# Looking up three of four gathers of a later tile ahead of the turn two tiles back, in a recommender tower on one Trainium2 core

## Chip, cores and metric

One core of one Trainium2 chip runs the whole program. The metric is the device time of one execution in microseconds (us), the median of several runs. The outputs are compared with a float32 reference.

## What is computed

For each of 2048 batch rows, eight embedding rows of 1024 numbers are taken from eight tables by index. Fields 2 and 3 go through a two-layer network with tanh; pairs of fields go through a two-layer "and" network (pairs 0,1 and 2,3) and an "or" network (pair 4,5); fields 6 and 7 are added as they are. The mean of the five summands, with 16 dense features, goes through a small network to one number per batch row:

```python
t = tanh(relu(x_not @ Wn1 + bn1) @ Wn2 + bn2)          # fields 2, 3
pair(v, W1, b1, W2, b2) = relu(v @ W1 + b1) @ W2 + b2   # and: (0,1), (2,3); or: (4,5)
z = (and_out.sum + or_out.sum + e6 + e7) / 5
h = relu([z, dense] @ W_top1 + b_top1); h = relu(h @ W_top2 + b_top2); y = h @ W_top3
```

## The kernel before

Since indices repeat, the kernel first computes on the tables, not on the batch: the fields' halves of each pair's first layer are applied to every row of tables 0 to 5 and stored in DRAM as `half[f]` (the first 1130 us or so). The second layers Wa2 and Wo2 are folded with W_top1. What then remains for a batch row is gathering, adding, relu, and one product with 512 columns. That last part is where the change lies.

**The last part.** The batch is cut into 4 chunks (`c`) of 512 rows, each chunk into 4 tiles of 128 rows, and each chunk has three sources: REMAINING (fields 6 and 7), OR (fields 4 and 5) and AND (fields 0 to 3). For each source and tile:

- GpSimd (POOL) issues indirect DMAs, one gather of 128 rows of 4 KB for each field (`lookup`, L621, the DMA itself at L626). A slot holds two gathered fields, `looked[slot][0]` and `looked[slot][1]` (shown as looked0 and looked0b in the trace for slot 0, "looked" in merged rows). There are four slots. REMAINING and OR use slot `tile`; an AND tile takes two slots, `2*tile % 4` for fields 0 and 1 and `(2*tile+1) % 4` for fields 2 and 3, so that AND tiles 0 and 2 share slots 0 and 1, and tiles 1 and 3 share slots 2 and 3.
- VectorE (DVE) adds the fields (`add_rows`, L1156, the add at L1167). For an AND tile it adds the second slot, whose sum ScalarE (ACT) rectifies (`relu_second`, L826, L830); then it adds the first slot, and a third instruction (L1176) rectifies that sum and adds the other. It signals `and_summed`.
- TensorE (PE) turns the 128x1024 sum by eight transposes into two PSUM banks (`turn`, L1327, L1345), waiting for the sum and for `turned_lo` of the turn before, since both use the same two banks. It signals `turned`.
- ACT copies the turned halves to the high part (`turn_hi`, L817, L823), and DVE subtracts it to get the low part (`turn_lo`, L1179; L1190, for OR L1187). This is the split that the three-pass product needs.
- `multiply` (L1349) runs 24 matmuls of 512 columns (L1228 to L1230), one m-block of 128 outputs at a time; each source has four blocks.

**Order.** No planner is at work; every engine's order is written out, and each engine runs its list strictly in order. PE's loop: for each source and m from 0 to 3, first the turn of tile m of the *following* source, then the multiply of block m of the present one. So the four AND tiles are turned between the four OR blocks. At OR block 1 of chunks 1 to 3 comes `top2` of the chunk before (L1380), at block 2 its `top3` (L1390); in chunk 0 there is nothing of these. ACT and DVE follow the same loop through a `turn_out` each (L853, L1194): ACT rectifies the sum of the *following* tile (AND only), then copies the present turn; DVE adds the rows of the *following* tile, then splits the present turn. `turn_after` (L377) tells which tile follows.

POOL's list for a chunk (`chunk`, L636): four REMAINING tiles, four OR tiles, four AND tiles, each lookup behind the wait that frees its slot. For AND tiles 2 and 3 the first slot waits for the turn of AND tile 0 or 1 (which reads `looked[slot][0]`), and the second slot for `and_summed` of that tile.

Of the kernel before, what the change touches and what calls it, by code (L numbers as in the profile page):

```python
# [24 lines left out]
NOTS, ANDS, ORS = [2, 3], [0, 1, 2, 3], [4, 5]  # L25
# [18 lines left out]
TILES = CHUNK // P  # L44
# [157 lines left out]
def table_path(nc, first_loads, t):  # L202

    with ExitStack() as ctx:
# [154 lines left out]
        and_summed = sem("and_summed")  # L359
        turned = sem("turned")  # L360
# [11 lines left out]
        REMAINING, OR, AND = range(SOURCES)  # L372
# [7 lines left out]
        def exists(c, *_):  # L380
            return c < CHUNKS
# [16 lines left out]
        def set_quarter(s, row, col, h):  # L398

            b = (2 + s) * KB + col * HALF_KB + 2 * h  # L400
            return t["w_blocks"][b:b + 2, :, row * HALF_KB:(row + 1) * HALF_KB, :].rearrange("b p k c -> p b k c")

        def quarter(ap):
            return ap.rearrange("p (b k c) -> p b k c", b=2, k=HALF_KB)
# [38 lines left out]
        with nc.Block() as block:  # L443
# [129 lines left out]
            @block.gpsimd  # L573
            def _(pool):
                pool.memset(identity[:], 0.0).then_inc(identity_ready, 1)
                pool.wait_ge(identity_ready, 1)
                pool.affine_select(out=identity[:], in_=identity[:], compare_op=ALU.not_equal, fill=1.0,
                                   base=0, pattern=[[-1, P]], channel_multiplier=1).then_inc(identity_ready, 1)

                def weight_sums(s, h):  # L580

                    job = 2 * s + h
                    b11, b12, b21, b22 = [part[:] for part in parts]
                    if job:
                        pool.wait_ge(sums_stored, 64 * job)
                    for part, (row, col) in ((b11, (0, 0)), (b12, (0, 1)), (b21, (1, 0)), (b22, (1, 1))):
                        pool.dma_start(quarter(part), set_quarter(s, row, col, h)).then_inc(parts_landed, 16)
                    pool.wait_ge(parts_landed, 64 * (job + 1))
                    pool.tensor_tensor(b11, b12, b11, ALU.subtract).then_inc(sums_made, 1)
                    pool.wait_ge(sums_made, 4 * job + 1)  # L590
                    pool.tensor_tensor(b12, b22, b12, ALU.subtract).then_inc(sums_made, 1)
                    pool.wait_ge(sums_made, 4 * job + 2)
                    pool.tensor_tensor(b22, b22, b11, ALU.subtract).then_inc(sums_made, 1)
                    pool.wait_ge(sums_made, 4 * job + 3)
                    pool.tensor_tensor(b21, b21, b22, ALU.subtract).then_inc(sums_made, 1)
                    pool.wait_ge(sums_made, 4 * job + 4)
                    for i, part in ((0, b11), (1, b22), (2, b12), (3, b21)):
                        pool.dma_start(sums_t[s, i, h], part).then_inc(sums_stored, 16)

                pool.wait_ge(x_split, 2)  # L600
                for s in range(SETS):
                    for h in range(2):
                        weight_sums(s, h)

                def store(u, result):
                    unit = HALF_UNITS[u]
                    place = PLACE[u][result]
                    side, tile = {"C11": (0, 0), "C12": (1, 0), "C21": (0, 1), "C22": (1, 1)}[result]
                    at = unit.k * COLS + tile * ROWS
                    pool.wait_ge(done[result], u + 1)  # L610
                    pool.dma_start(half[unit.field][at:at + ROWS, side * WIDE:(side + 1) * WIDE],  # L611
                                 out_ring[0:ROWS, place, :]).then_inc(half_stored[place], 16)

                for u in range(UNITS):
                    store(u, "C11")
                    store(u, "C22")
                    store(u, "C21")
                    store(u, "C12")
                pool.wait_ge(consts_landed, 16 * 2)

                def lookup(slot, c, tile, fields):  # L621
                    pool.sem_inc(slot_taken, 1)
                    for j, f in enumerate(fields):
                        index = ids_now[:, c % 2, tile * FIELDS + f:tile * FIELDS + f + 1]
                        src = t["tables"][f] if f in REMAINING_FIELDS else half[f]
                        pool.indirect_dma_start(  # L626
                            out=looked[slot][j], out_offset=None, in_=src,
                            in_offset=bass.IndirectOffsetOnAxis(ap=index.bitcast(U32), axis=0),
                            bounds_check=src.shape[0] - 1, oob_is_err=False,
                        ).then_inc(looked_up[slot], 16)  # L630

                def halves_stored():
                    for place in range(OUT_PLACES):
                        pool.wait_ge(half_stored[place], 16 * STORES[place])

                def chunk(c):  # L636
                    pool.tensor_copy(ids_now[:, c % 2, :], ids[:, c, :]).then_inc(ids_ready, 1)
                    pool.wait_ge(ids_ready, c + 1)
                    turned_at = lambda source, tile: PER_CHUNK * c + source * TILES * 2 + 2 * (tile + 1)
                    for tile in range(TILES):  # L640

                        if c and tile % 2 == 0:
                            pool.wait_ge(turned, turned_at(AND, 2 + tile // 2) - PER_CHUNK)
                        elif c:
                            pool.wait_ge(and_summed, 4 * (c - 1) + 2 + tile // 2 + 1)
                        elif tile == 0:

                            pool.wait_ge(products, PRODUCTS * UNITS)
                            halves_stored()
                        elif tile == 3:  # L650

                            pool.wait_ge(fold_x_split, FOLD_UNITS)
                        lookup(tile, c, tile, REMAINING_FIELDS)
                    for tile in range(TILES):
                        pool.wait_ge(turned, turned_at(REMAINING, tile))
                        lookup(tile, c, tile, ORS)
                    for tile in range(TILES):
                        for second, fields in enumerate((ANDS[0:2], ANDS[2:4])):
                            slot = (2 * tile + second) % 4
                            if tile < 2:  # L660
                                pool.wait_ge(turned, turned_at(OR, slot))
                            elif second:
                                pool.wait_ge(and_summed, 4 * c + tile - 2 + 1)
                            else:
                                pool.wait_ge(turned, turned_at(AND, tile - 2))
                            lookup(slot, c, tile, fields)
                for c in range(CHUNKS):
                    chunk(c)

            @block.scalar  # L670
            def _(act):
# [145 lines left out]
                def turn_hi(c, source, tile):  # L817
                    func = ACT.Relu if source == OR else ACT.Copy
                    x_hi = top_x[(SOURCES * c + source) % 2][0]
                    for h in range(2):  # L820
                        n = PER_CHUNK * c + (source * TILES + tile) * 2 + h
                        act.wait_ge(turned, n + 1)
                        act.activation(x_hi[:, 4 * h:4 * h + 4, tile * P:(tile + 1) * P],  # L823
                                       bank[4 + h][:].rearrange("p (b c) -> p b c", b=4), func).then_inc(turned_hi, 1)
# [28 lines left out]
                def turn_out(c, source, tile):  # L853

                    following = turn_after(c, source, tile)
                    if exists(*following) and following[1] == AND:
                        relu_second(following[0], following[2])
                    turn_hi(c, source, tile)

                for tile in range(TILES):  # L860
                    if tile % 2 == 0:
# [17 lines left out]
            def _(dve):  # L879
# [314 lines left out]
                def turn_out(c, source, tile):  # L1194

                    following = turn_after(c, source, tile)
                    if exists(*following):
                        add_rows(*following)
                    turn_lo(c, source, tile)

                add_rows(0, REMAINING, 1)
                for tile in range(TILES):
# [548 lines left out]
```

## Time and profile before

| | us |
|---|---|
| median of 3 runs (lowest to highest) | 1514.35 (1513.69 to 1516.45) |
| the profiled execution's own time | 1518.03 |
| its span, first to last instruction | 1516.4 |
| TensorE busy in the span | 1461.8 (96%) |
| mean granted TensorE clock | 0.988 of full |

The span is what the profile's rows are timed in; the profiled execution's own time is 1.6 us longer than its span. Busy time is the union of an engine's instructions; matmuls are pipelined, so rows of matmuls overlap.

### The profile page before, as it was taken

The numbers are of one execution on the slowest core, as the hardware profiler recorded it, in microseconds if no ns is written. First come the engines' busy times: TensorE is split into PE (matmuls) and PEld (weight loads), VectorE is DVE, ScalarE is ACT, GpSimd is POOL, SyncE is SP. The second block draws the span as 40 slices with busy tenths as digits, with TensorE's granted clock in tenths as the row PEclk, the third lists the DMA queues.
The fourth block names the chain that finished last, engine by engine and source line by source line (L and its number), as shares of the span: only waits on it lengthen the run. The fifth ranks groups of instructions, "written<-read, shape, count | busy, mean of one in ns | idle before, by whom it ended". The sixth has DMA issues, their size and how long they took to land.

```text
span 1516.4 us, 16071 instructions
## 1 busy us (share of the span) xinstructions
PE 1461.8 (96%) x6416; PEld 1169.5 (77%) x6416; DVE 692.3 (46%) x862; ACT 360.2 (24%) x544; POOL 341.0 (22%) x350
## 2 busy tenths in 40 slices
PE   6999999999998998998999999999999899999998
PEld 5888888888886777776777777777877777787775
DVE  4321142111236686585666765554445534445340
ACT  3111121111232253242222432221112222222221
POOL 2644544200000110100111101102004434435320
PEclk9999999999999999999999999999999999999999
DMA  8777677432353465354333644333426645657440
GB/s 298 279 254 256 214 268 268 157 102 82 112 158 101 152 236 164 109 213 145 107 109 109 222 148 137 103 108 122 148 103 204 230 152 195 197 156 250 139 152 1
DMA packets 82630, 252.51 MB, mean 167 GB/s; under 512 B 9336, under 2 KB 29944, under 8 KB 81528
## 3 DMA queue, kind: packets, MB, share of 16 engines
q0 software_dynamic: 36928, 130.38, 27.1%
q1 hardware_dynamic: 23432, 99.97, 18.4%
q10 hardware_dynamic: 22192, 21.10, 4.2%
q8 instruction: 52, 0.85, 0.2%
q14 instruction: 26, 0.21, 0.0%
HBM read 184.45 MB, written 66.96 MB: 166 GB/s over the span
## 4 chain that ended last, share of the span: by engine, by line
PE 86%; DVE 7%; DMA 4%; issue 1%; POOL 1%; ACT 0%; SPq 0%; POOLq 0%; DVEq 0%; ACTq 0%
PE bank L1228 27%; PE bank L1229 27%; PE bank L1230 27%; PE bank L1345 3%; DVE w_slot L975 2%; DMA looked1b<-half,ids_now 2%; PE bank L1380 1%; DMA x_new<-x_pieces_in 1%; DVE x_ring L915 1%; DVE looked L1167 1%; PE bank L1390 0%; DMA x_first<-x_pieces_in 0%; DMA x_new<-tanh_t 0%; POOL looked L626 0%; POOL looked0b L626 0%
## 5 line engine op out<-in xcount | busy, mean ns | idle before, releaser
L1228 PE MATMUL bank<-w_slot,x_ring 128*125 128x512 f32 (+1 forms) x940 | 375.8, 400 | 22.0 <-DVE out_ring L931 11.4
L1229 PE MATMUL bank<-w_slot,x_ring 128*125 128x512 f32 (+1 forms) x940 | 374.8, 399 | 0.0
L1230 PE MATMUL bank<-w_slot,x_ring 128*125 128x512 f32 (+1 forms) x940 | 373.4, 397 | 0.0
L1228 PEld LDWEIGHTS bank<-w_slot,x_ring 128*125 128x125 f32 (+1 forms) x940 | 177.0, 188 | 71.5 <-issue 19.6
L611 POOL DMA_DIRECT2D half<-out_ring x116 | 62.6, 540 | 716.1 <-DVE out_ring L938 296.9
L1228 PE MATMUL bank<-x_ring,w_slot 128*128 128x500 f32 (+2 forms) x520 | 204.6, 394 | 13.1 <-DVE w_slot L412 13.1
L1230 PEld LDWEIGHTS bank<-w_slot,x_ring 128*125 128x125 f32 (+1 forms) x940 | 177.0, 188 | 44.7
L1229 PEld LDWEIGHTS bank<-w_slot,x_ring 128*125 128x125 f32 (+1 forms) x940 | 176.9, 188 | 43.3
L1228 PE MATMUL bank<-w_slot,w_slot 128*128 128x500 f32 (+1 forms) x512 | 202.4, 395 | 0.1
L1230 PE MATMUL bank<-x_ring,w_slot 128*128 128x500 f32 (+2 forms) x520 | 202.4, 389 | 0.0
L1229 PE MATMUL bank<-x_ring,w_slot 128*128 128x500 f32 (+2 forms) x520 | 202.0, 388 | 0.0
L1230 PE MATMUL bank<-w_slot,w_slot 128*128 128x500 f32 (+1 forms) x512 | 200.8, 392 | 0.0
L707 ACT ACTIVATE x_ring<-x_new 128x500 fp32r<-128x500 f32 x203 | 120.4, 619 | 311.3 <-PE bank L1230 113.1
L915 DVE TENSOR_TENSOR x_ring<-x_new,x_ring 128x500 fp32r<-128x500 f32 x203 | 130.9, 671 | 59.4 <-ACT x_ring L707 59.3
L689 ACT ACTIVATE out_ring<-bank,columns 128x500 f32<-128x500 f32 x80 | 54.3, 678 | 339.0 <-PE bank L1230 338.1
L1229 PE MATMUL bank<-w_slot,w_slot 128*128 128x500 f32 x320 | 124.4, 389 | 0.0
L1228 PEld LDWEIGHTS bank<-x_ring,w_slot 128*128 128x128 f32 x520 | 99.0, 190 | 32.7 <-DVE w_slot L412 13.1
L1229 PEld LDWEIGHTS bank<-x_ring,w_slot 128*128 128x128 f32 x520 | 99.1, 191 | 20.3 <-issue 0.5
L1230 PEld LDWEIGHTS bank<-x_ring,w_slot 128*128 128x128 f32 x520 | 98.7, 190 | 20.3
L1230 PEld LDWEIGHTS bank<-w_slot,w_slot 128*128 128x128 f32 x512 | 96.7, 189 | 21.1
L1228 PEld LDWEIGHTS bank<-w_slot,w_slot 128*128 128x128 f32 x512 | 96.7, 189 | 20.3 <-issue 0.5
L626 POOL DMA_INDIRECT looked<-half,ids_now x48 | 50.8, 1059 | 148.9 <-PE bank L1345 139.3
(98 smaller groups left out, 1346.0 us busy)
## 6 DMA issues: line engine op xcount, KB each, us to landing
half<-out_ring POOLq DMA_DIRECT2D x116, 250.0 KB, 2.7
x_new<-x_pieces_in SPq DMA_DIRECT2D x27, 1000.0 KB, 5.5
w_part<-w_blocks_in POOLq DMA_DIRECT2D x32, 512.0 KB, 7.4
sums_t<-w_part POOLq DMA_DIRECT2D x32, 512.0 KB, 4.9
w_raw<-w_blocks_in SPq DMA_DIRECT2D x28, 512.0 KB, 7.4
w_slot_raw<-sums_t SPq DMA_DIRECT2D x22, 512.0 KB, 7.9
hidden_t<-out_ring ACTq DMA_DIRECT2D x40, 250.0 KB, 4.2
x_new<-hidden_t SPq DMA_DIRECT2D x10, 1000.0 KB, 6.1
```

The source lines that it names most:

```text
L611: pool.dma_start(half[unit.field][at:at + ROWS, side * WIDE:(side + 1) * WIDE], out_ring[0:ROWS, place, :]).then_inc(half_stored[place], 16)
L626: pool.indirect_dma_start(out=looked[slot][j], out_offset=None, in_=src, in_offset=bass.IndirectOffsetOnAxis(ap=index.bitcast(U32), axis=0 ...
L689: act.activation(out_ring[:, ring, 0:2 * COLS], bank[ring][:, 0:2 * COLS], func, bias=columns[:, col + j:col + j + 1]).then_inc(not_evacua ...
L707: act.activation(operand(i)[0], raw_operand[o], ACT.Copy).then_inc(operand_rounded, 1)
L915: dve.tensor_tensor(lo, raw_operand[o], hi, ALU.subtract).then_inc(operand_split, 1)
L975: dve.tensor_tensor(lo, quarter(raw_half_weights(o, h)), hi, ALU.subtract).then_inc(placed_split, 1)
L1167: op = dve.tensor_tensor(a, a, b, ALU.add)
L1228: pe.matmul(out, s_hi, m_hi, start=start, stop=False, skip_group_check=goes_on)
L1229: pe.matmul(out, s_hi, m_lo, start=False, stop=False, skip_group_check=goes_on)
L1230: return pe.matmul(out, s_lo, m_hi, start=False, stop=stop, skip_group_check=goes_on)
L1345: last = pe.transpose(bank[4 + h][:, b * P:(b + 1) * P], looked[slot][0][:, kb * P:(kb + 1) * P], identity[:])
L1380: last = pe.matmul(bank[6 + m][:], wt2[:, kb, m * P:(m + 1) * P], top_ring[kb % 2], start=(kb == 0), stop=(kb == M1 - 1))
```

## The change

POOL's lookups of AND tiles 2 and 3 are reordered: after one wait for `and_summed` of the tile two back come the two gathers of the second slot and field 1's gather of the first slot, which go to places that only the adds have read; then the wait for that tile's turn, and then field 0's gather. On ACT and DVE, where the following tile is AND tile 2 or 3, the present turn is copied and split before the following tile's rows are rectified and added; everywhere else the order stays.

```diff
-                def lookup(slot, c, tile, fields):
+                def lookup(slot, c, tile, fields, which=(0, 1)):
                     pool.sem_inc(slot_taken, 1)
-                    for j, f in enumerate(fields):
+                    for j in which:
+                        f = fields[j]
...
-                    for tile in range(TILES):
-                        for second, fields in enumerate((ANDS[0:2], ANDS[2:4])):
-                            slot = (2 * tile + second) % 4
-                            if tile < 2:
-                                pool.wait_ge(turned, turned_at(OR, slot))
-                            elif second:
-                                pool.wait_ge(and_summed, 4 * c + tile - 2 + 1)
-                            else:
-                                pool.wait_ge(turned, turned_at(AND, tile - 2))
+                    for tile in range(2):
+                        for slot, fields in ((2 * tile, ANDS[0:2]), (2 * tile + 1, ANDS[2:4])):
+                            pool.wait_ge(turned, turned_at(OR, slot))
                             lookup(slot, c, tile, fields)
+                    for tile in range(2, TILES):
+                        pool.wait_ge(and_summed, 4 * c + tile - 2 + 1)
+                        lookup((2 * tile + 1) % 4, c, tile, ANDS[2:4])
+                        lookup((2 * tile) % 4, c, tile, ANDS[0:2], (1,))
+                        pool.wait_ge(turned, turned_at(AND, tile - 2))
+                        lookup((2 * tile) % 4, c, tile, ANDS[0:2], (0,))
...
                 def turn_out(c, source, tile):
 
                     following = turn_after(c, source, tile)
-                    if exists(*following) and following[1] == AND:
+                    late = following[1] == AND and following[2] >= 2
+                    if exists(*following) and following[1] == AND and not late:
                         relu_second(following[0], following[2])
                     turn_hi(c, source, tile)
+                    if late:
+                        relu_second(following[0], following[2])
...
                 def turn_out(c, source, tile):
 
                     following = turn_after(c, source, tile)
-                    if exists(*following):
+                    late = following[1] == AND and following[2] >= 2
+                    if exists(*following) and not late:
                         add_rows(*following)
                     turn_lo(c, source, tile)
+                    if late:
+                        add_rows(*following)
```

## Rows read from the trace of the kernel before

**Rows 1.** The profile's first part, and the chain that ended last, by engine
```profile
PE 1461.8 (96%) x6416; PEld 1169.5 (77%) x6416; DVE 692.3 (46%) x862; ACT 360.2 (24%) x544; POOL 341.0 (22%) x350
...
PE 86%; DVE 7%; DMA 4%; issue 1%; POOL 1%; ACT 0%; SPq 0%; POOLq 0%; DVEq 0%; ACTq 0%
```

**Rows 2.** Waits of PE's weight loads, last part: us in total, times, longest
```profile
PEld bank L1345 <- DVE looked L1176: 13.4, 4, 5.2
```

**Rows 3.** PE by stretches, start to start of turns: us, busy (x), clock, DMA share, GB/s
```profile
1176.93:1183.29 6.36, 6.36 (x33) 1.00 0.32 95
1183.29:1194.61 11.32, 6.50 (x33) 0.96 0.92 329
1194.61:1203.76 9.15, 9.15 (x32) 0.68 0.45 135
1224.73:1232.90 8.17, 8.17 (x37) 1.00 0.45 128
1274.26:1284.62 10.36, 8.32 (x38) 1.00 0.95 342
1284.62:1294.66 10.04, 10.04 (x37) 0.83 0.56 178
1365.04:1375.12 10.08, 8.35 (x37) 1.00 0.89 304
1375.12:1383.49 8.37, 8.37 (x36) 1.00 0.63 205
1454.02:1464.37 10.35, 8.30 (x38) 1.00 0.94 323
1464.37:1472.84 8.47, 8.47 (x36) 1.00 0.08 30
```

**Rows 4.** PE's timeline, chunk 0: start us, us, instruction [idle before <- releaser]
```profile
1163.52 1.03 PE L1345 MATMUL bank<-identity,looked 128*128 128x128 f32 x8
...
1194.61 1.94 PE L1345 MATMUL bank<-identity,looked 128*128 128x128 f32 x8 [4.82 <-DVE top_low L1190]
```

**Rows 5.** POOL's timeline, chunk 0, gathers of AND tiles 1 and 2
```profile
1172.11 1.00 POOL L626 DMA_INDIRECT looked<-half,ids_now  x1 [4.04 <-PE bank L1345]
1173.41 0.99 POOL L626 DMA_INDIRECT looked3b<-half,ids_now  x1 [0.30 <-issue]
1178.81 2.00 POOL L626 DMA_INDIRECT looked<-half,ids_now  x1 [4.41 <-PE bank L1345]
...
1183.72 1.00 POOL L626 DMA_INDIRECT looked1b<-half,ids_now  x1 [0.30 <-issue]
```

**Rows 6.** DVE's timeline, chunk 0
```profile
1164.79 1.29 DVE L1187 SCALAR_TENSOR_TENSOR x_ring<-bank,x_ring 128x512 fp32r<-128x512 f32 x2 [4.08 <-ACT x_ring L823]
...
1168.40 1.23 DVE L1176 SCALAR_TENSOR_TENSOR looked<-looked,looked 128x1024 f32<-128x1024 f32 x1
...
1178.72 1.23 DVE L1167 TENSOR_TENSOR looked<-looked,looked3b 128x1024 f32<-128x1024 f32 x1 [5.94 <-DMA looked3b<-half,ids_now]
...
1182.30 1.27 DVE L1190 TENSOR_TENSOR top_low<-bank,w_slot 128x512 fp32r<-128x512 f32 x2
1190.22 1.23 DVE L1167 TENSOR_TENSOR looked<-looked,looked1b 128x1024 f32<-128x1024 f32 x1 [6.65 <-DMA looked1b<-half,ids_now]
...
1193.78 1.28 DVE L1190 TENSOR_TENSOR top_low<-bank,w_slot 128x512 fp32r<-128x512 f32 x2
```

**Rows 7.** ACT's timeline, chunk 0, copies of the turns of AND tiles 0 and 1
```profile
1180.95 1.06 ACT L823 ACTIVATE w_slot<-bank 128x512 fp32r<-128x512 f32 x2
...
1192.44 1.06 ACT L823 ACTIVATE w_slot<-bank 128x512 fp32r<-128x512 f32 x2
```

**Rows 8.** DMA issues at 1173.4, 1361.7 and 1183.7: count, us from issue to landing
```profile
looked3b<-half,ids_now POOLq DMA_INDIRECT x1, 5.3
...
looked0b<-half,ids_now POOLq DMA_INDIRECT x1, 5.4
...
looked1b<-half,ids_now POOLq DMA_INDIRECT x1, 6.5
```

## Prediction

> **What bounds the kernel now.** I read the profile's first part and the chain of waits first: PE is busy 96% of the span and holds 86% of the chain [rows 1], so the kernel is bound by PE, and another engine matters only where it makes PE stop. Next come the waits of PE's two queues in the last part: the weight loads of the turns waited 13.4 us in four places, once per chunk, the longest 5.2 us, for the instruction that finishes an AND sum [rows 2]. Then I cut PE's timeline from the start of one turn to the start of the next [rows 3]. The reader should see a beat. A turn and a multiply take 6.36 us (first row, from AND tile 0's turn to AND tile 1's in chunk 0); with a top2 between, 8.17 us (fourth row); with a top3, 8.37 us (eighth row). From AND tile 1's turn to AND tile 2's the four chunks show 11.32, 10.36, 10.08 and 10.35 us, with only 6.50, 8.32, 8.35 and 8.30 us of it busy: PE stands still there. From tile 2's turn to tile 3's they show 9.15, 10.04, 8.37 and 8.47. In the first two of these PE is busy throughout, but the granted clock is 0.68 and 0.83: after the stall the array runs for a while at 1.2 instead of 2.4 GHz. In chunks 2 and 3 the clock stays at 1.00 after a similar stall.
>
> **Where the stall comes from.** Follow chunk 0. The first gather of AND tile 2 is issued at 1178.81, after AND tile 0's turn; four gathers are issued one behind the other and the last starts at 1183.72 [rows 5]. It lands 6.5 us later [rows 8], at 1190.22, where DVE begins to add [rows 6]. DVE had the split of AND tile 1's turn queued behind this add, and ACT the copy behind the rectifying; so that turn, ended at about 1184.3, is copied only at 1192.44 [rows 7] and split at 1193.78 [rows 6], and PE starts the turn of tile 2 at 1194.61 after 4.82 us idle [rows 4]. Two things thus end late together: the last gather, and a split behind it in two queues. The change takes up both.
>
> **Part 1, POOL.** Nothing is added or removed but a few semaphore increments on POOL: four gathers per tile stay four. Three of tile 2's gathers move ahead of the wait for the turn. Their new wait, the sum of AND tile 0, is over at 1168.40 + 1.23 = 1169.6 [rows 6], while POOL is busy with tile 1's gathers until 1173.41 + 0.99 = 1174.4 [rows 5]; so they start there, 1.3 us apart (1172.11 to 1173.41), and are out by 1178.3. The fourth starts where today's first does, 1178.81. Behind that wait in POOL's queue stands only the rest of the chunk's list. The last landing moves from 1190.2 to 1178.81 + 5.3 (what a gather next to another takes [rows 8]) = 1184.1, or, if that first issue is stretched by 1.0 and it lands as late as 6.5, 1186.3. DVE needs it for its second add, see below, at 1186.9. So in no chunk is the gather of tile 2 last any more.
>
> **A rule weighed.** That fourth gather is issued beside DVE's adds and takes 2.00 us on POOL, where the one at 1172.11 takes 1.00 [rows 5]; the adds, the finishing instruction and the split run from 1178.72 to 1183.57 [rows 6]. So DVE costs it 1.0 us, not the 4.8 us of the whole run. The Trainium skill, page "SBUF — State Buffer", section "SBUF: two separate sides", describes an exclusive lock between VectorE and GpSimd in which the loser fully blocks for the whole instruction. If it held POOL through the whole run of DVE instructions, the landing would be 1183.57 + 5.3 = 1188.9, about 2 us late in chunk 0 alone, and the gain 2 us smaller; by the row it is nothing. I take the row.
>
> **Part 2, ACT and DVE.** For AND tile 1's turn (start T) the copy no longer waits for the gathers. The undisturbed rhythm is that of the turn at T = 1163.52 [rows 4]: the split starts at T + 1.27, the two adds and the finishing instruction follow, and it ends at 1168.40 + 1.23 = T + 6.11; the second add starts one add earlier, at T + 3.6 [rows 6]. That is exactly the order split, then adds, which the change gives to tiles 2 and 3. PE starts about 0.2 us after its releaser (first half of the split at 1193.78 done near 1194.4, turn at 1194.61 [rows 4, 6]). So tile 2's turn can start at T + 6.3, with a weight load ahead of it up to T + 6.5. PE's own beat brings it there at T + 6.36 in chunk 0 and T + 8.17 and more in the others. Chunk 0: 0 to 0.15 us of stall, twice (tiles 2 and 3); I take 0.1 in all. Chunks 1 to 3: none, with 1.7 us to spare, which also covers late gathers. For T = 1183.29 the second add is at 1186.9, the need used above.
>
> **Tile 3 in chunk 0.** Three gathers wait for AND tile 1's sum, ready about 1182.4, and take until 1186.4; the fourth lands 5.3 to 6.5 later, stretched or not, at 1191.7 to 1193.9; the need is 1183.29 + 6.36 + 3.6 = 1193.25. Cost 0 to 0.65 us; I take 0, the nearer end being the plain duration.
>
> **What is late next: AND tile 1.** Its own order is unchanged. Its last gather, issued at 1173.41, lands at 1178.7, its sum is ready about 1182.4 and the first half of tile 0's split near 1182.95 [rows 6], after the copy at 1180.95 [rows 7]; PE starts at 1183.29, on its beat [rows 3]. There is only some 0.15 us to spare, and now three more gathers are issued right behind. What that does to it the trace does not show directly. A second gather with none behind it took 5.3, one with two more behind it 5.4 (chunk 2), and a fourth of four 6.5 [rows 8]. So the bounds are 0 and 1.2 us a chunk. I take 0.1, the near row, which the slack mostly absorbs: 0.2 us in all four chunks. A gain from here is excluded, since PE is on its beat.
>
> **The sum.** Excess over the beat between turns [rows 3]: chunk 0, 11.32 - 6.36 = 4.96 and 9.15 - 6.36 = 2.79 (the clock); chunk 1, 10.36 - 8.17 = 2.19 and 10.04 - 8.37 = 1.67 (the clock again); chunk 2, 10.08 - 8.17 = 1.91; chunk 3, 10.35 - 8.17 = 2.18 and 8.47 - 8.37 = 0.10. Together 15.8 us. Left over: 0.1 in chunk 0 and 0.2 at tile 1. The gain is 15.5 us. PE goes on without a stop behind each AND stage and is the chain to the end, so all of it reaches the end. The profiled execution took 1518.03 us; it becomes 1502.5. It stood 3.7 us above the median of the runs; for the median I take the same gain, 1514.35 - 15.5 = 1498.9, rounded to 1499.
>
> **The rivals.**
>
> *The early gathers hold up tile 1 a little.* The three gathers that now follow tile 1's share its DMA engines, and its last one lands 1.2 us later (6.5 against 5.3). PE then stalls 1.2 - 0.15, about 1.05 us, in each chunk: 4.2 us, and the time is 1503. For it: the DMA share is 0.92 and the rate 329 GB/s where four or more gathers are under way, against 0.32 and 95 GB/s where one pair is [rows 3]. Against it: 5.4 against 5.3.
>
> *Slower than before: they hold it up fully.* If gathers in flight were served side by side, tile 1's last would end with the third of the early ones, 3 x 1.3 = 3.9 us later. PE would stall 3.75 us in each chunk before tile 1's turn, 15.0 us, and a stall of that size brings the lower clock behind it, 2.79 us in chunk 0 and 1.67 in each other at the prices seen, 7.8 us. The net is 22.8 - 15.5 = 7.3 us slower, 1522. It decides from a delay of about 2.1 us a chunk with the clock lost, 4 us without. The rows of 5.3 and 5.4 speak plainly against it [rows 8].
>
> *The clock is not the stall's.* The low clock in chunks 1 and 0 might come whatever the stall does. Against: the two stretches before them are at 0.96 and 1.00, and chunks 2 and 3 show none [rows 3]. Then 4.46 us of the gain stay out: 1503.
>
> *It does not do what it says.* The early gathers go early only if the new wait is over. In chunk 0 it is, by 4.8 us. If it were not, or if the DMA queue were simply full (0.92 in the stall), the last gather would still land where it does: 1514, no change.
>
> **How the numbers follow.** The forecast, 1497 to 1501, has 0.75; each of the two cases at 1503 has 0.07, the case of no change 0.05, the slow one 0.06. A difference of 0.2%, 3 us, is about what a measurement of this kernel can tell from none. Faster by more than that: 0.75 + 0.14 = 0.89; the same 0.05; slower 0.06. The range is to take in the unknown terms: at the low end 1499 less the 0.3 left over and about 2 for runs that differ by that among themselves; at the high end both bounds, 4.2 at tile 1 and 0.65 at tile 3, with 1.5 for the scatter: 1497 to 1505.
>
> **What the changed profile would show.** Turn to turn in the AND stage 6.4, 6.4, 6.4 us in chunk 0 and 6.4, 8.2, 8.4 in the others, all at clock 1.00. On POOL five gathers in a row, a short wait, then one, in place of two and eight. ACT's copy 0.6 us after the start of tile 1's turn instead of 9. PE's wait for the finished sum nearly gone. Wrong would be: a stall before AND tile 1's turn, with tile 1's last gather landing later than 5.4 us; a stall of over 0.5 us before tile 2 in chunks 1 to 3; or clock under 1.00 with no stall ahead of it.

## The result, and the profile after

| | before | after |
|---|---|---|
| median, lowest to highest | 1514.02 (1508.52 to 1516.45), 4 runs | 1494.51 (1493.89 to 1500.77), 4 runs |
| the profiled execution's own time, span | 1518.03, 1516.4 | 1500.77, 1499.1 |
| PE busy | 1461.8 (96%) | 1454.2 (97%) |
| mean granted clock | 0.988 | 0.992 |

The ratio is 0.9885, 95% interval 0.9848 to 0.9923. The median fell by 19.5 us where 15.5 was forecast, to 1494.5, below the range of 1497 to 1505. The one profiled execution came to 1500.77 where 1502.5 was forecast for it. Of the 17.3 us between the two profiled executions, 16.0 lie in the last part, as the rows below show. Before the cause of the gap to the range, the stage itself.

PE of the changed kernel, cut from the start of one turn to the start of the next as in [rows 3] (us, busy (x), granted clock, DMA share, GB/s). The first three rows are chunk 0 from AND tile 0 on, the fourth is the plain beat with a top2, then come tiles 1 to 2 and 2 to 3 of chunks 1, 2 and 3:

```profile
1175.39:1181.75 6.36, 6.36 (x33) 1.00 0.94 346
1181.75:1188.08 6.33, 6.33 (x33) 1.00 0.69 231
1188.08:1194.44 6.36, 6.36 (x33) 1.00 0.68 213
1223.55:1231.72 8.17, 8.17 (x38) 1.00 0.43 130
1264.90:1273.06 8.16, 8.16 (x37) 1.00 0.80 265
1273.06:1281.41 8.35, 8.35 (x38) 1.00 0.54 165
1351.61:1359.78 8.17, 8.17 (x37) 1.00 0.73 235
1359.78:1368.03 8.25, 8.25 (x37) 1.00 0.62 194
1438.66:1446.93 8.27, 8.27 (x38) 1.00 0.73 238
1446.93:1455.29 8.36, 8.36 (x37) 1.00 0.09 37
```

Busy time equals the stretch in each row, every stretch is on the beat, and the clock is 1.00 throughout. The 11.32 and 9.15 us of chunk 0 have become 6.33 and 6.36. From AND tile 0's turn in chunk 0 to AND tile 3's in chunk 3, the stretch called "the last part" below, PE took 1472.84 - 1176.93 = 295.91 us before and 1455.29 - 1175.39 = 279.90 after, 16.0 us less.

POOL's timeline in chunk 0, against [rows 5]:

```profile
1170.57 1.00 POOL L627 DMA_INDIRECT looked<-half,ids_now  x1 [4.03 <-PE bank L1352]
1171.87 1.00 POOL L627 DMA_INDIRECT looked3b<-half,ids_now  x1 [0.30 <-issue]
1173.17 0.99 POOL L627 DMA_INDIRECT looked<-half,ids_now  x1 [0.31 <-issue]
1174.47 1.00 POOL L627 DMA_INDIRECT looked1b<-half,ids_now  x1 [0.30 <-issue]
1175.77 0.99 POOL L627 DMA_INDIRECT looked0b<-half,ids_now  x1 [0.30 <-issue]
1177.27 1.82 POOL L627 DMA_INDIRECT looked<-half,ids_now  x1 [0.51 <-issue]
```

Five gathers in a row, then the one that needs the turn. DVE and ACT, against [rows 6, 7]:

```profile
1177.00 1.22 DVE L1171 TENSOR_TENSOR looked<-looked,looked3b 128x1024 f32<-128x1024 f32 x1 [5.76 <-DMA looked3b<-half,ids_now]
...
1183.02 1.29 DVE L1194 TENSOR_TENSOR top_low<-bank,w_slot 128x512 fp32r<-128x512 f32 x2 [1.17 <-ACT w_slot L824]
1184.22 1.22 DVE L1171 TENSOR_TENSOR looked<-looked,looked1b 128x1024 f32<-128x1024 f32 x1
1185.35 1.22 DVE L1171 TENSOR_TENSOR looked<-looked,looked0b 128x1024 f32<-128x1024 f32 x1
1186.63 1.22 DVE L1180 SCALAR_TENSOR_TENSOR looked<-looked,looked 128x1024 f32<-128x1024 f32 x1
```

```profile
1182.38 1.09 ACT L824 ACTIVATE w_slot<-bank 128x512 fp32r<-128x512 f32 x2 [2.10 <-PE bank L1352]
```

AND tile 1's turn starts at T = 1181.75. The copy follows at T + 0.63, where before it came at T + 9.15; the split at T + 1.27; neither add shows a wait for a DMA; the sum is ready at 1187.85 = T + 6.10.

### The profile page after: what moved, and what is told of

The parts are those of the page before. It is cut to its first block, busy times and chain, and to the rows that moved or that the text cites. A ratio compares the mean times of both kernels' runs of the same rounds, so it can differ in the third digit from the quotient of the medians.

```text
span 1499.1 us, 16079 instructions
## 1 busy us (share of the span) xinstructions
PE 1454.2 (97%) x6416; PEld 1165.0 (78%) x6416; DVE 691.6 (46%) x862; ACT 361.5 (24%) x544; POOL 344.7 (23%) x350
## 4 chain that ended last, share of the span: by engine, by line
PE 91%; DVE 5%; DMA 2%; issue 1%; ACT 1%; SPq 0%; DVEq 0%; ACTq 0%
PE bank L1235 29%; PE bank L1236 28%; PE bank L1237 28%; PE bank L1352 3%; PE bank L1387 2%; DVE w_slot L979 2%; DMA x_new<-x_pieces_in 1%; DVE x_ring L919 1%; PE bank L1397 0%; DMA x_new<-tanh_t 0%; DMA x_first<-x_pieces_in 0%; DVE w_slot L410 0%; PE bank L1321 0%; PE bank L1368 0%; DVE x_new L911 0%
## 5 line engine op out<-in xcount | busy, mean ns | idle before, releaser
L1235 PEld LDWEIGHTS bank<-w_slot,x_ring 128*125 128x125 f32 (+1 forms) x940 | 176.5, 188 | 72.1 <-issue 19.5
L919 DVE TENSOR_TENSOR x_ring<-x_new,x_ring 128x500 fp32r<-128x500 f32 x203 | 131.0, 672 | 59.8 <-ACT x_ring L708 59.7
L897 DVE CAST w_slot<-x_new 128x2000 fp32r<-128x2000 f32 x10 | 14.9, 1494 | 153.7 <-PE bank L1237 105.0
```

The costliest lines, as they stand in the source:

```text
L897: dve.tensor_copy(hi, raw).then_inc(x_rounded, 1)
L919: dve.tensor_tensor(lo, raw_operand[o], hi, ALU.subtract).then_inc(operand_split, 1)
L1235: pe.matmul(out, s_hi, m_hi, start=start, stop=False, skip_group_check=goes_on)
```

## The experiments

e1 to e4 were timed on one chip, e5 to e8 on a second, e9 and e10 on a third, each beside the kernel before; every ratio below is to that kernel on the same chip. Lines are those of each run's own kernel file. In all, ten more executions were traced. What each trace gave:

| run | own time | a unit of the first stage | the last part |
|---|---|---|---|
| before | 1518.03 | 43.52 | 295.91 |
| e4, before again | 1514.34 | 43.52 | 295.48 |
| e3, order alone | 1512.93 | 43.52 | 291.25 |
| e7, tile 2's gathers alone | 1498.81 | 42.88 | 284.58 |
| after | 1500.77 | 43.52 | 279.90 |
| e1, after again | 1494.34 | 42.88 | 280.86 |
| e8, after again | 1502.88 | 43.52 | 281.27 |
| e10, after again | 1500.28 | 43.52 | 279.66 |
| e2, lookups alone | 1495.28 | 42.88 | 280.24 |
| e5, two early gathers | 1493.10 | 42.88 | 280.76 |
| e6, order from tile 1 | 1493.63 | 42.88 | 279.56 |
| e9, the same again | 1500.83 | 43.52 | 280.38 |

Times are in us. A unit is 192 matmuls of 500 columns in the first 450 us, the two layers with relu and tanh, far ahead of anything the change touches.

**e1 and e4: both kernels again.** No edit.

> The changed kernel as it is, timed beside the kernel before on one chip. Two theories of why the gain came out as 19.5 us between medians where 15.5 was forecast. Scatter: the AND stage gives 15 to 16 us in every run, and the other 4 us are between executions and chips; then the two timed side by side differ by 15 to 17 us, and the trace has the four spans from AND tile 1's turn to tile 3's at 12.7 us in chunk 0 and 16.3 to 16.6 in chunks 1 to 3. Dearer stall: in a usual execution the stall of before costs more than in the one traced (the low clock behind it in all four chunks, about 1.7 us each in chunks 2 and 3); then they differ by 18 to 20 us.

> The kernel before, once more. Scatter: ratio 1 within 0.2%, and in the trace the low clock behind the stall in chunks 0 and 1 as before, excess over the beat again 15 to 16.5 us. Dearer stall: low clock behind the stall in three or four chunks, excess 18 to 20 us.

The changed kernel came to 0.990 of before (0.9871 to 0.9929), which is 15 us; the kernel before against itself to 0.9992 (0.9971 to 1.0013). The last part is 14.6 us shorter (295.48 - 280.86). Scatter held, if at its lower edge of 15 us, and dearer stall fell: e4 shows low clock behind the stall in two chunks, as before, its excess over the beat is 15.5 us, and its last part is within 0.5 us of the other trace's. Where in the stage the clock is lost does vary: expected again in chunks 0 and 1, it came in chunks 0 and 2. Here are chunks 0 and 2 of e4, tiles 1 to 2 and 2 to 3:

```profile
1180.04:1191.07 11.03, 6.49 (x34) 0.97 0.93 328
1191.07:1198.76 7.69, 7.69 (x32) 0.82 0.34 92
1358.76:1370.10 11.34, 8.31 (x38) 1.00 0.89 318
1370.10:1380.05 9.95, 9.95 (x37) 0.83 0.48 154
```

Behind a stall of about the same length chunk 0 lost 1.3 us in place of 2.8, and chunk 2, at 1.00 in [rows 3], now lost 1.6.

The two executions of the changed kernel differ ahead of the last part. One unit of the first stage, PE alone, in the execution of 1500.77 us:

```profile
101.95:145.47 43.52, 43.52 (x193) 1.00 0.60 202
```

and in e1's, of 1494.34 us:

```profile
100.98:143.86 42.88, 42.88 (x193) 1.00 0.58 204
```

The work is the same, PE never idles, the granted clock is 1.00 in both, and yet a matmul comes every 226.7 ns in one and every 223.3 in the other. In these two the pace holds for the whole stage, so its end comes at 450.11 against 444.02 us: 6.1 of the 6.4 us between the two times. Behind that stage they run alike: from 500 to 1100 us a matmul of 512 columns comes every 232 ns in both.

**e2: the lookups alone.** POOL's part of the diff; `turn_out` on ACT and DVE as before.

> POOL's part alone; ACT and DVE keep the adds ahead of the split. Theory A (the late landing is the cause, and the order only carries it on): the last gather of tile 2 lands at about 1184 us of chunk 0 while DVE is at tile 1's sum until 1183.6, so both adds and the split are over by 1188.5, ahead of PE's beat of 1189.65: no stall, the whole gain, 15 to 16 us below before, the same as the full change within 0.7 us. Theory B (the order matters as much): the split still stands behind adds, and half or more of the stall is left in chunk 0 or in all, a gain of 8 to 12 us.

0.989 (0.9858 to 0.9921), last part 280.24: theory A. DVE in chunk 0 of e2, tile 1's turn at 1175.80:

```profile
1175.86 1.21 DVE L1168 TENSOR_TENSOR looked<-looked,looked1b 128x1024 f32<-128x1024 f32 x1
1177.31 1.23 DVE L1168 TENSOR_TENSOR looked<-looked,looked0b 128x1024 f32<-128x1024 f32 x1 [0.24 <-DMA looked<-half,ids_now]
1178.57 1.23 DVE L1177 SCALAR_TENSOR_TENSOR looked<-looked,looked 128x1024 f32<-128x1024 f32 x1
1179.71 1.28 DVE L1191 TENSOR_TENSOR top_low<-bank,w_slot 128x512 fp32r<-128x512 f32 x2
```

With the gathers there in time, adds and split in either order are over ahead of PE. The order is needed in one place only: tile 3 in chunk 0, where the split stood behind an add that waited for a gather and PE took 6.93 us in place of 6.36 from turn to turn.

**e3: the order alone.** The diff's two `turn_out`s; POOL as before.

> The order on ACT and DVE alone; POOL's lookups as before. Theory A: the last gather of tile 2 still lands near 1190.2, the adds end 3.65 us later, and only the half split of 0.55 to 0.65 us behind them goes: 0.6 us a chunk, 2.4 us, and up to 1.7 more if chunk 1 thereby keeps its clock: 1.5 to 4 us below before. Theory B: the turn's split done early frees half of the stall or more: 6 us or more below before.

0.997 (0.9942 to 0.9998), last part 291.25, 4.2 to 4.7 us shorter than the two traces of before: near A's upper end, 0.2 to 0.7 above it, and under B's 6. Chunk 0 and chunk 2, tiles 1 to 2 and 2 to 3:

```profile
1182.55:1191.28 8.73, 6.64 (x34) 1.00 0.90 306
1191.28:1199.31 8.03, 8.03 (x32) 0.79 0.73 237
1358.32:1368.73 10.41, 8.38 (x38) 1.00 0.91 320
1368.73:1378.61 9.88, 9.88 (x36) 0.83 0.64 208
```

The stall and the low clock behind it remain. Chunk 0 gained more than its 0.6 us, because in this execution the first gather behind the turn took 1.00 us, not 2.00, and the fourth landed in 5.7, not 6.5: 1.8 us of luck. POOL and DVE side by side show where the 1.00 comes from:

```profile
1177.94 1.00 POOL L627 DMA_INDIRECT looked<-half,ids_now  x1 [4.41 <-PE bank L1352]
```

```profile
1178.12 1.23 DVE L1171 TENSOR_TENSOR looked<-looked,looked3b 128x1024 f32<-128x1024 f32 x1 [6.21 <-DMA looked3b<-half,ids_now]
```

Here the add began 0.18 us after the gather; in the trace of before it began at 1178.72, 0.09 us ahead of the gather at 1178.81 [rows 5, 6]. The two parts of the change do not add up: the lookups bring the whole gain alone, the order under a third of it.

**e5: two early gathers.**

```diff
                         lookup((2 * tile + 1) % 4, c, tile, ANDS[2:4])
-                        lookup((2 * tile) % 4, c, tile, ANDS[0:2], (1,))
                         pool.wait_ge(turned, turned_at(AND, tile - 2))
-                        lookup((2 * tile) % 4, c, tile, ANDS[0:2], (0,))
+                        lookup((2 * tile) % 4, c, tile, ANDS[0:2])
```

> The change with two gathers ahead of the turn in place of three: field 1's goes behind it, next to field 0's. If the last landing is what counts, by the rows two are enough: the last gather then starts 1.3 to 2.3 us later and lands near T + 2.7 us in chunk 0 (T is the start of AND tile 1's turn), where the second add needs it at T + 3.6. So turn to turn 6.36 and 6.4 us in chunk 0 and 8.2 and 8.3 in the others as with three, the same time as the change within 1 us. If three are needed, 1 us or more of stall comes back in chunk 0 and the last part is 1 to 3 us longer.

Last part 280.76, chunk 0 at 6.45 and 6.47 us; 0.990 (0.9866 to 0.9933). Two are enough, as the rows said. Chunk 0 is 0.2 us longer than in the profile after, but the change itself took 6.43 and 6.61 us there in e8, so nothing shows that the third gather buys anything.

**e7: tile 2's gathers alone.** The loop over tiles 2 and 3 is left for tile 2; tile 3 gets back its old waits and order.

```diff
-                    for tile in range(2, TILES):
+                    for tile in range(2, 3):
...
+                    pool.wait_ge(turned, turned_at(AND, 1))
+                    lookup(2, c, 3, ANDS[0:2])
+                    pool.wait_ge(and_summed, 4 * c + 1 + 1)
+                    lookup(3, c, 3, ANDS[2:4])
```

> Only AND tile 2's gathers go early; tile 3's wait as before. By the step from the rows: in chunk 0 tile 3's last gather lands 12 to 13 us after tile 1's turn, the adds take 3.65 more, PE can start tile 3's turn at 16 to 17 where its beat is 12.7, so a stall of 3.4 to 4.4 us comes in there, with 1.3 to 2.8 us of low clock behind it; chunks 1 to 3, whose beat is 16.5, lose 0 to 0.6 each. In all 5 to 8 us longer in the last part than the change, nearly all of it in chunk 0. If tile 3's early gathers were idle (its stall in before was only what tile 2's passed on), the time is the change's within 1 us.

0.9907 (0.9872 to 0.9941); last part 284.58, 4.7 us longer than in the profile after, all in chunk 0. PE from tile 2 to 3 and from there to the next turn, and the first two stretches of chunk 1:

```profile
1181.51:1190.89 9.38, 6.51 (x34) 1.00 0.94 328
1190.89:1198.91 8.02, 8.02 (x32) 0.79 0.64 201
1263.04:1271.33 8.29, 8.29 (x38) 1.00 0.54 155
1271.33:1279.67 8.34, 8.34 (x37) 1.00 0.80 263
```

The stall is 9.38 - 6.36 = 3.0 us, less than the 3.4 to 4.4 expected, and the low clock behind it 8.02 - 6.36 = 1.7; so the whole, 4.7, is just under the expected 5 to 8. A stall put in at another place brings the low clock with it there; chunk 0 without it is at 1.00. Chunks 1 to 3 lost 0 to 0.15. So of the change's 16 us, tile 3's early gathers are worth about 4.7, all in chunk 0, where no top2 or top3 lengthens the beat. Before, tile 2's late turn had covered for them.

**e8 and e10: the change again. e6 and e9: the order from tile 1 on.** In both `turn_out`s:

```diff
-                    late = following[1] == AND and following[2] >= 2
+                    late = following[1] == AND and following[2] >= 1
```

> The changed kernel again, beside the three variants. Executions traced so far show two paces in the first 450 us: the first stage's 192 matmuls of a unit take 43.5 us in four of them and 42.9 in two, some 6 us in all, and the run times fall into groups near 1494 and 1501. If that pace is what moved the medians, this trace shows one of the two values and nothing between, and its own time is 1494 to 1496 with the quick pace and 1500 to 1502 with the slow one, the last part from AND tile 0's first turn to the last AND turn being 280 to 281 us in either. If the spread is in the last part, that stretch differs by several us.

> The change, with copy and split ahead of the adds for AND tile 1 too. In one of eight chunks traced with the changed lookups, tile 1's last gather took 6.6 us to land in place of 5.1 to 5.6, and PE stood still 1.06 us before tile 1's turn. If the slack there is what is short, the new order lets the gather be 0.7 us later without loss: at 5.3 nothing changes (6.36 and 6.44 us from tile 0's turn to tile 1's), at 6.6 the stall is 0.5 instead of 1.06. So the same time as the change within 0.5 us. A rival: the adds now start behind the split, at 1.2 us after their gather landed instead of at once, and PE waits for the sum 0.1 to 0.7 us in every chunk: up to 3 us slower than the change.

> The change with copy and split ahead of the adds for tile 1 too, again, to see whether the better last part (279.6 us against 279.9 to 281.3 with the change as it is) holds, and what the order does where tile 1's last gather of chunk 3 lands late. Slack theory: with a landing of 6.6 or more in chunk 3 the stretch from tile 0's turn to tile 1's is 6.9 to 7.1 us, not 7.5; with 5.7 or less it is 6.45. The last part 279.5 to 280.4 us, and the run times those of the change within 1 us. Rival, that the order costs where nothing is late: 6.5 us or more in chunks 0 to 2.

> The changed kernel once more on the same chip. Pace of the first stage 43.5 or 42.9 us a unit and nothing between, own time near 1501 or 1494 accordingly; chunk 3's tile 1 waits about 1.1 us if its last gather takes 6.6 us, as in two of three traces so far, and not otherwise; last part 280 to 281.3 us.

The unit in the table came out as one of the same two values in all four, and in all twelve traces: 43.52 seven times, 42.88 five times, nothing between. But a pace is not fixed for an execution. e9 began at the quick one and went over to the slow one at 58 us. Here are 96 matmuls of 500 columns on either side, PE alone:

```profile
20.60:42.04 21.44, 21.44 (x98) 1.00 0.90 335
58.46:80.22 21.76, 21.76 (x98) 1.00 0.64 227
```

That is 223.3 and 226.7 ns a matmul, both at clock 1.00. Between them stands the only uneven place in e9's stage: one weight load started 0.44 us after the one ahead of it in place of 0.22, and the next two matmuls came after 255 and 308 ns. Ten of the other traces have no such place from 21 us to the end of the stage and kept their pace; the kernel before has one at 58 us too, with 465 and 301 ns, and was slow on both sides.

The own times follow the pace: the changed kernel and its near variants take 1493.1 to 1495.3 with the quick pace, 1500.3 to 1502.9 with the slow one, and all have 279.6 to 281.3 us in the last part. (e8's 1502.88 and e10's last part, 279.66, lie just outside the bands that were expected for them.) Most of those 1.7 us is chunk 3. Landing of AND tile 1's last gather in chunk 3, first in e1, then in e8 (us from issue to landing):

```profile
looked3b<-half,ids_now POOLq DMA_INDIRECT x1, 6.6
```

```profile
looked3b<-half,ids_now POOLq DMA_INDIRECT x1, 6.7
```

and PE before tile 1's turn, in e1 and in e8:

```profile
1432.31 0.63 PE L1352 MATMUL bank<-identity,looked 128*128 128x128 f32 x4 [0.91 <-DVE x_ring L1194]
```

```profile
1440.63 0.63 PE L1352 MATMUL bank<-identity,looked 128*128 128x128 f32 x4 [0.98 <-DVE x_ring L1194]
```

From tile 0's turn to tile 1's it took 7.51 and 7.58 us in chunk 3, against 6.44 to 6.65 in the other traces with early gathers, e9 apart. With the gathers not followed by others (before, e4, e3) this landing took 5.0 to 5.6 us in all twelve chunks; followed by early ones, 5.1 to 5.7, but for three 6.6 or 6.7, all in chunk 3. e9 had one of them, 6.7, and with its order lost 6.97 - 6.44 = 0.5 us where the change lost 1.1, within the 6.9 to 7.1 us that the slack theory gave. The order costs nothing where nothing is late (6.36 and 6.44 in the others). In the run times e6 (0.9878, 0.9844 to 0.9911) and e9 (0.9907, 0.9873 to 0.9942) cannot be told from the change beside them, e8 (0.9872, 0.9835 to 0.9909) and e10 (0.9903, 0.9869 to 0.9936).

## Why the prediction was right or wrong

**Where the stall comes from, and parts 1 and 2: right.** The last landing was the cause (e2 has the whole gain), and the split behind the adds only passed it on (e3). Each stretch came out as forecast: 6.33 and 6.36 for 6.4, 8.16 to 8.27 for 8.2, 8.25 to 8.36 for 8.4. The adds ended at T + 6.10 for T + 6.11. The 0.1 us left in chunk 0 did not appear in three of the four traces of the change. In e8 0.3 us were left: a gather for tile 3 took 1.90 us instead of 1.0, the next one landed at 1192.85, after DVE's first add was done, and tile 3's turn came 6.61 us after tile 2's. Most of it is tile 3's term, put at 0 with 0.65 as its bound.

**A rule weighed: right in its price, wrong in how the rule was read.** The fourth gather took 1.82 us, as the row of 2.00 said, and it cost nothing in chunk 0: that stretch is 6.33 us, on the beat, and not 2 us longer. But the 2 us came from holding POOL through a whole run of DVE instructions, and the rule does not say that. The Trainium skill's page "SBUF — State Buffer", section "SBUF: two separate sides", gives the lock to whichever starts first, for one whole instruction. The traces agree. The add at 1177.00 ended at 1178.22, and the gather, issued at 1177.27, ended 0.87 us later. Over all twelve traces, 421 gathers of the last part were issued while an add of gathered rows was running; 411 of them ended 0.86 to 0.90 us after that add did, and so took up to 2.05 us, and the ten others took 1.00, the add having begun less than 0.02 us ahead of them. Where DVE was reading the PSUM banks at the issue (481 gathers), or had nothing running for more than another 0.13 us (583), the gather took 1.0 to 1.1 us, even when an add began right behind it, as in e3.

**What is late next: right in kind.** It is AND tile 1. I took 0.2 us for four chunks; the traces of the change show 0 to 0.2 in two, and 1.1 in two (e1 and e8), all in chunk 3. That is the first rival, price 1.05, in one chunk of four and in two of four traces. A stall there with a landing later than 5.4 us was also one of the prediction's own signs of being wrong, and it came. The rival of gathers served side by side, and with it "slower than before", fell: three gathers behind did not delay the landing by 3.9 us but by 0 to 0.3, at most by 1.3.

**The sum: right.** 15.5 us were forecast, 16.0 measured in the last part of the two profiled executions, and 14.2 to 16.3 over the two traces of before and four of the change. That the low clock goes with the stall was the right reading; e7 moved the two together, and the rival that it comes whatever the stall does fell with it.

**From the sum to the median: wrong.** The step that failed is "for the median I take the same gain", with "1.5 for the scatter" and "about 2 for runs that differ by that among themselves". Executions of this kernel do not scatter by 1.5 us around a median. The first stage has two paces 6 us apart, and of the changed kernel's first four executions three were near 1494 and one, the one traced, at 1500.77 with the slow pace. The three were not traced; by their times, 1493.9 to 1494.8, they had the quick pace (1494.34 in e1), and so the median showed it. The three of before that I had seen spanned 2.8 us and told nothing of it. How far a median of four falls to one side is chance. Over all executions timed, 22 of the change have the mean 1497.5 us and the median 1497.7 (ten at 1489.6 to 1494.8, twelve at 1496.7 to 1502.9); 61 of the kernel before have 1512.8 and 1513.6 (1503.0 to 1520.8). The difference is 15.3 of means and 15.9 of medians, where 15.5 was forecast, and the time for the median, 1499, is 1.3 us from it. The range should have taken in both paces. The 18 us between the fastest and the slowest execution of before are more than the 6 us of the paces: its mean granted clock, where it is on record (57 executions), ran from 0.986 to 0.993, and the seven at 0.987 took 1517.4 us on average, the ten at 0.991 1510.5. Three times within 0.2% of each other do not bound what a fourth can do.

What sets the pace is open. The traces of the change show it both ways (slow in after, e8 and e10, quick in e1), so it is no property of the code; both traces of the kernel before are slow, so that its quick pace is only inferred from the spread of its times. In eleven traces one pace holds from the first unit to the end of the stage; e9's changed at a short break in the stream of weight loads, though the kernel before had such a break and kept its pace. The two units above do not differ in PE's stalls (none), in the clock or in the DMA rate (within 1%). VectorE's work beside them does differ: over six units it was busy 57.5 to 59.7 us in the seven slow traces and 60.1 to 66.3 in the five quick ones. Which of the two is cause and which effect, or whether either is, no run here shows. It wasn't tried to run that stage by itself.

## What to carry to other kernels

Where a buffer is read twice, first by an add and later by a transpose, the halves come free at different times; waiting for each one's own last reader took three of four gathers off the path, and here two would have done. Cut the bound engine's timeline into beats and sum the excess over the undisturbed beat: that priced the gain within 0.5 us for the profiled pair, and within 1.3 us for the farthest pair of traces, low clock included. Then don't put the median of three runs as the zero: look at a stretch the change cannot touch, and compare kernels by the stretch that it does touch.

## What was not expected of the hardware

TensorE at full granted clock streamed the same matmuls of 500 columns every 223.3 or 226.7 ns. Eleven of twelve traces kept one pace for the whole stage, and e9 went from the quick to the slow one at a break of a quarter of a us. The low clock behind a stall is not fixed by the stall's length: stalls of 1.6 to 5 us cost from 0 to 2.8 us, and the same chunk lost 1.3 in one execution and 2.8 in another. A gather that is issued while a VectorE add of two gathered rows is running ends 0.86 to 0.90 us after that add (411 of 421 cases), and keeps GpSimd for up to 2.05 us in place of 1.0; issued ahead of the add, or beside a VectorE instruction that reads PSUM, it takes 1.0 to 1.1, unless another VectorE instruction on SBUF alone is running (1.4 to 2.0 in 48 cases).
